# Dealing three PSUM banks by when a unit begins, in the attention stage of a gated cross-attention and feed-forward layer

## The chip, the cores and the metric

The kernel runs on one core of one Trainium2 chip. The metric is the device time of one execution in microseconds (us), taken as the median of several runs. One further execution was recorded by the hardware profiler. All times inside that execution are counted from its first instruction.

## The reference, cut to what matters

`x` is 8 x 100 tokens of width 1024, `ctx_512` the context of which 100 tokens per batch item take part (the causal mask hides the rest). Of the functions below, `bitlinear` is the feed-forward product with quantised activations and weights.

```python
def _L0_xattn_ref(q, latent_kv, Wq, Wkv_expand, Wout):      # 16 heads of 64
    qp = q @ Wq.T
    kv = latent_kv @ Wkv_expand.T
    k, v = jnp.split(kv, 2, axis=-1)
    ...
    scores = jnp.einsum('bhqd,bhkd->bhqk', qh, kh) * inv_sqrt_d
    scores = jnp.where(causal, scores, jnp.finfo(scores.dtype).min)
    attn = jax.nn.softmax(scores, axis=-1)
    out = jnp.einsum('bhqk,bhkd->bhqd', attn, vh)
    ...
    return out @ Wout.T

def activation_quant(x):
    scale = 127.0 / jnp.clip(jnp.max(jnp.abs(x), axis=-1, keepdims=True), EPS, None)
    return jnp.clip(jnp.round(x * scale), -128.0, 127.0) / scale

def weight_quant(w):
    scale = 1.0 / jnp.clip(jnp.mean(jnp.abs(w)), EPS, None)
    return jnp.clip(jnp.round(w * scale), -1.0, 1.0) / scale

x = x + jnp.tanh(g_xattn[0]) * _L0_xattn_ref(_layernorm(x), ctx_512, Wq, Wkv_expand, Wout)
x = x + jnp.tanh(g_ffn[0]) * _L0_ffn_ref(_layernorm(x), w1, w2)   # bitlinear, gelu, bitlinear
```

## The kernel before

The program is written out by hand, engine by engine, with a semaphore for each kind of event. Five instruction streams run beside each other: PE (TensorE matmuls), DVE (VectorE), ACT (ScalarE), POOL (GpSimd) and SP (the queue that issues the DMAs). Each executes its stream in the order in which the code writes it, so an instruction that waits holds up all that stands behind it on its engine.

The stages are: the first layer norm and the transposes of x (0 to 46 us), the attention (52 to 229 us), the output projection with the second layer norm (to 290 us), and the two feed-forward products. Beside the attention the two weight matrices of the feed-forward part are loaded in tiles of 128 x 1024 through four staging buffers: first their magnitudes are summed (`abs_tile`, ACT, L633, and `sum_tile`, DVE, L907), then the first matrix is rounded by POOL (`round_tile`, L519) and turned to signs or clipped, the odd tiles by ACT (`sign_tile`, L621), the even ones by DVE (`clip_tile`, L901). POOL's rounding of tile t waits for the sign or clip of tile t - 4. The second matrix goes the same way later; its scale is summed by DVE at L914 and spread by a small matmul of PE (L1278).

The attention is a loop of 32 **slots**: slot s handles head s % 2 of head pair s // 4 for one half of the batch. Every engine walks through the same slots. For each of the 8 head pairs c there are six projection **units**. Those of pair 0 come ahead of the loop; those of c from 1 to 6 are spread over the slots 4(c-1) to 4(c-1)+3 by the table `slot_units`, one pair ahead of their use, and those of pair 7 over slots 24 to 28:

- K0 and K1 in the first of the four slots (L1213, copied out of PSUM by ACT in `copy_unit`, L614),
- Q0 and Q1 (`split_product`, L1187: 24 matmuls each, copied by ACT at L616). Q0 begins in the first slot with 6 of its 24 matmuls (`part_of_q`), goes on with 18 in the second, where Q1 also does its first 3; the other 21 of Q1 are in the third slot,
- V0 and V1 in the fourth (L1219, copied by DVE in `copy_v`, L895).

Beside these stand 14 units M in the loop, one for each remaining 128-row piece of Wq and Wout: DVE finds the largest magnitude of each row of a piece (`largest`, L808 to L810), PE spreads these over the partitions with one small matmul (L1210), and DVE searches the peak in the result (`find_peak`, L816). Its peak is the scale by which ACT (`split_hi`, L605) and DVE (`split_lo`, L833) split the piece into two half-precision parts. Table `job_slot` says in which slot each M stands; slots 12, 16, 20 and 24 have both an M and K0, K1. One unit S (L1278) spreads the first weight scale.

All units share three PSUM banks. Before the change a unit's bank is its number in the order in which units end (`NUMBER`, L229), modulo 3, and a unit waits until the unit three numbers earlier has been copied out:

```python
u = NUMBER[c, kind, half]
if u >= 3 and 0 in ks:
    unit_copied(pe, unit_order[u - 3])
```

In a slot PE does, in this order: `scores` of two heads in every even slot (L1240 adds the mask, L1246 the products; it waits until the exponentials of the two slots before are done), the slot's units (`project`), the first part of Q0, `turn_p` (L1256), and `weigh_v` in the even slots (L1269). ACT does the exponentials (L665, four per slot, waiting for the minima), the sign steps L621, the copies of K and Q, the copy of the turned probabilities (L680, waits for `turn_p` and `weigh_v`), the copy of the weighted values (L686), `split_hi`, and `abs_tile`. DVE does the reciprocals of the sums (L963), the minima over each row of scores (L970, one per slot), the clips L901, the low part of the weighted values (L955), `copy_v`, then the search and the largest magnitudes, `split_lo`, and `sum_tile`.

## Time and profile before

| what | us |
|---|---|
| median of 3 runs | 477.29 |
| the three runs | 476.95, 477.29, 480.47 |
| the profiled execution's own time | 479.97 |
| its span, first to last instruction | 478.2 |
| PE busy in the span | 434.2 |
| DVE, ACT, POOL busy | 285.4, 261.7, 155.7 |

The span is what the rows count in; the profiled execution's own time holds 1.8 us that lie around it. A timeline row gives the start, the duration and, in brackets, how long the engine sat idle before it and what ended the wait. PE's durations are modelled and overlap the next instruction's start, so the distance between starts is the pace.

### The profile page before, as it was taken

The page shows a single profiled execution, that of the slowest core. Times are in us where ns is not written, and L with a number is a line of the kernel's source. Part 1 is how long each engine was busy: PE and PEld are TensorE (multiplying, and loading weights), DVE is VectorE, ACT ScalarE, POOL GpSimd, SP SyncE. Part 2 cuts the span into 40 slices and gives each one's busy share as a digit, 9 for nine tenths or more (in the row PEclk, how much of TensorE's full clock was granted, in tenths as well). Part 3 has the DMA queues.
Part 4 walks back from the last instruction along what each step waited for, and adds up shares of the span by engine and source line. Part 5 has one row for each costly group of instructions (what it writes and reads, how often), then busy time and mean ns, then how long its engine had stood idle before and what let it go on. Part 6 is the DMA issues. An engine that isn't in the chain of part 4 may idle for free.

```text
span 478.2 us, 7997 instructions
## 1 busy us (share of the span) xinstructions
PE 434.2 (91%) x2934; PEld 265.4 (55%) x2934; DVE 285.4 (60%) x577; ACT 261.7 (55%) x584; POOL 155.7 (33%) x145
## 2 busy tenths in 40 slices
PE   0676989999898989899999999999998999999996
PEld 0355565757575756576656665455543456655553
DVE  2586676677868898864223843879896584122111
ACT  3464667777657777867367883677676540000000
POOL 1202011020238787851000002488658760000000
PEclk9996999999999999899999999999998999999999
DMA  7960286888419878579659733449987984100111
GB/s 226 297 258 2 86 287 248 286 293 320 155 45 365 301 244 325 183 242 374 227 192 336 237 116 133 151 145 251 225 208 213 259 136 91 56 35 34 41 49 37
DMA packets 51751, 92.18 MB, mean 193 GB/s; under 512 B 29664, under 2 KB 31712, under 8 KB 51584
## 3 DMA queue, kind: packets, MB, share of 16 engines
q1 hardware_dynamic: 51712, 91.67, 60.2%
q8 instruction: 24, 0.39, 0.3%
q14 instruction: 15, 0.12, 0.1%
HBM read 81.82 MB, written 3.28 MB: 178 GB/s over the span
## 4 chain that ended last, share of the span: by engine, by line
PE 59%; DVE 18%; ACT 7%; DMA 5%; issue 5%; POOL 4%; SPq 1%; ACTq 0%; POOLq 0%; DVEq 0%
PE pair L1187 23%; PE pair L1391 18%; PE pair L1219 5%; PE pair L1354 4%; DMA region_c<-ctx_t 3%; PE bank L1269 2%; DVE region_w L833 2%; ACT region_q L665 2%; DVE h_part L1066 2%; DVE wm L808 2%; POOL region_i L519 2%; ACT region_aw L734 2%; POOL region_i L539 2%; DMA region_aw<-region_c 2%; DVE region_w L901 1%
## 5 line engine op out<-in xcount | busy, mean ns | idle before, releaser
L1354 PE MATMUL pair<-region_w,region_q 128*128 128x512 fp8e4 (+1 forms) x448 | 89.7, 384 | 1.3 <-ACT region_aw L734 1.1
L519 POOL TENSOR_SCALAR region_i<-stage,wtot 128x1024 int16<-128x1024 f32 x64 | 74.4, 1172 | 47.4 <-DVE region_w L901 26.2
L1187 PE MATMUL pair<-region_x,region_w 128*128 128x400 f16 x384 | 71.8, 342 | 7.0 <-ACT region_h L614 4.6
L555 POOL TENSOR_TENSOR region_q<-region_q,srcp 100x400 f32<-100x400 f32 x32 | 38.2, 1194 | 110.1 <-DVE srcp L963 110.1
L1187 PE MATMUL pair<-region_aw 128*128 128x400 f16 x384 | 66.8, 333 | 0.0
L1354 PEld LDWEIGHTS pair<-region_w,region_q 128*128 128x128 bf16 (+1 forms) x448 | 39.3, 99 | 48.3 <-issue 2.6
L1187 PEld LDWEIGHTS pair<-region_x,region_w 128*128 128x128 f16 x384 | 37.0, 100 | 38.1 <-ACT region_h L614 8.3
L1187 PEld LDWEIGHTS pair<-region_aw 128*128 128x128 f16 x384 | 37.2, 98 | 26.3
L633 ACT ACTIVATE region_i<-stage 128x1024 bf16<-128x1024 f32 x45 | 47.7, 1060 | 4.7 <-DMA stage<-w 2.8
L1155 DVE TENSOR_TENSOR region_q<-pair,region_q 128x384 f32<-128x384 f32 (+1 forms) x16 | 9.2, 574 | 60.3 <-PE pair L1391 58.2
L1391 PE MATMUL pair<-region_aw,region_w 128*128 128x416 bf16 x256 | 45.2, 339 | 0.0
L1391 PE MATMUL pair<-region_h,region_w 128*128 128x384 bf16 x256 | 42.8, 326 | 0.0
L1066 DVE TENSOR_REDUCE h_part<-region_aw 128x1 f32<-128x1024 f32 x25 | 30.3, 1213 | 17.5 <-ACT region_aw L734 17.5
L1213 PE MATMUL pair<-region_c,region_w 128*128 128x400 f32 x64 | 26.2, 557 | 16.0 <-DMA region_c<-ctx_t 16.0
L1391 PEld LDWEIGHTS pair<-region_aw,region_w 128*128 128x128 fp8e4 x256 | 25.0, 98 | 19.9
L734 ACT ACTIVATE region_aw<-pair,row 128x1024 f32<-128x1024 f32 x25 | 27.8, 1111 | 13.3 <-PE pair L1354 13.3
L539 POOL TENSOR_SCALAR region_i<-region_aw,row 128x1024 int16<-128x1024 f32 x25 | 30.9, 1246 | 11.7 <-DVE region_c L1103 5.5
L621 ACT ACTIVATE region_w<-region_i 128x1024 fp8e4<-128x1024 int16 x32 | 33.6, 1062 | 1.6 <-POOL region_i L519 1.6
L1391 PEld LDWEIGHTS pair<-region_h,region_w 128*128 128x128 fp8e4 x256 | 24.9, 98 | 16.2 <-issue 0.4
L665 ACT ACTIVATE region_q<-pair,least 100x100 f32<-100x100 f32 x64 | 21.2, 345 | 15.8 <-DVE least L970 15.8
L1219 PE MATMUL pair<-region_w,region_c 128*100 128x128 f32 x256 | 29.7, 274 | 0.0
L1219 PEld LDWEIGHTS pair<-region_w,region_c 128*100 128x100 f32 x256 | 28.2, 167 | 0.7
(158 smaller groups left out, 648.4 us busy)
## 6 DMA issues: line engine op xcount, KB each, us to landing
stage<-w SPq DMA_DIRECT2D x120, 512.0 KB, 4.7
region_w<-wq SPq DMA_DIRECT2D x8, 512.0 KB, 4.5
region_w<-wout SPq DMA_DIRECT2D x8, 512.0 KB, 5.5
region_w<-x_tok SPq DMA_DIRECT2D x8, 400.0 KB
region_x<-x_t SPq DMA_DIRECT2D x4, 800.0 KB, 6.9
region_w<-wkv SPq DMA_DIRECT2D x8, 256.0 KB, 4.5
out_t<-region_q SPq DMA_DIRECT2D x8, 208.0 KB, 1.9
out_t<-region_q SPq DMA_DIRECT2D x8, 192.0 KB, 1.9
```

The lines of the kernel that those rows point to most:

```text
L519: nc.gpsimd.tensor_scalar(wint[:, int_slot(t), :], stage_tile(n), wtot[:, p // 2, 2:3], 0.0, ALU.mult, ALU.add).then_inc(w_int, 1)
L539: nc.gpsimd.tensor_scalar(hint[:, c % 2], h_rows[:, t % 2, c, :], row[:, 8, t:t + 1], 0.0, ALU.mult, ALU.add).then_inc(h_int, 1)
L555: nc.gpsimd.tensor_tensor(sm[:, g % NSM], sm[:, g % NSM], srcp[:, g % 2, :].to_broadcast([S, HB, S]), ALU.mult).then_inc(normed, 1)
L621: nc.scalar.activation(quantised_tile(t), wint[:, int_slot(t), :].rearrange("p (k m) -> p k m", k=KC), ACT.Sign, saturate=False).then_inc( ...
L633: nc.scalar.activation(wint[:, 0, :].bitcast(BF16), stage_tile(n), ACT.Abs, accum_out=wsum[:, p // 2, i:i + 1]).then_inc(abs_done, 1)
L665: last = nc.scalar.activation(sm[:, s % NSM, b, :], bank[3 + s % 2][0:S, b * S:(b + 1) * S], ACT.Exp, bias=least[:, s % 2, b:b + 1], scale ...
L734: nc.scalar.activation(h_rows[:, t % 2, c, :], pair[i % 2][:, :], ACT.Gelu, scale=row[:, 6, t:t + 1])\
L1066: last = nc.vector.tensor_reduce(h_part[:, t % 2, c:c + 1], h_rows[:, t % 2, c, :], AX.X, ALU.max, apply_absolute_value=True)
L1187: last = nc.tensor.matmul(out, wk[a], xk[b], start=(k == first and n == 0), stop=(k == final and n == 2))
L1219: last = nc.tensor.matmul(bank[u % 3][0:S, b * P:(b + 1) * P], ctx_sb[:, k, n * S:(n + 1) * S], w[:, LC + k, :], start=(k == 0), stop=(k = ...
L1354: last = nc.tensor.matmul(out[g * REST:g * REST + w, :], x, w1_q[:, j:j + 4, kk, :], start=(kk == 0), stop=(kk == KC - 1))
L1391: last = nc.tensor.matmul(bank[(2 + u) % 4][:, 0:(CUT, WIDE)[half]], w2_q[:, o, kk, :], hq[half][:, kk, :], start=(kk == 0), stop=(kk == F ...
```

## The change

Five edits:

- Banks are dealt in the order in which units *begin* (`BANK`), and a unit waits for the unit that held its bank before (`LAST_IN`). Q0, which begins one slot before it ends, so no longer follows K0 in K0's bank.
- An M that stands ahead of a Q is held back and put inside the Q: behind the first two k of what that Q does in the slot (6 matmuls).
- An M in a slot that begins with K0 goes between K0 and K1.
- DVE takes the minima of both heads in the even slot, right behind each other, and none in the odd slot.
- ACT copies K and Q ahead of the slot's sign steps instead of behind them.

```diff
         for s, job in job_slot.items():
-            slot_units[s + 1] = [(job, "M", 0)] + slot_units.get(s + 1, [])
+            units = slot_units.get(s + 1, [])
+            lead = [u for u in units[:1] if u[1] == "K"]
+            slot_units[s + 1] = lead + [(job, "M", 0)] + units[len(lead):]
...
         NUMBER = {u: n for n, u in enumerate(unit_order)}
+        begun = []
+        for s in sorted(slot_units):
+            begun += sorted((u for u in slot_units[s] if u not in begun), key=lambda u: (u[1] != "M" or s < 0, NUMBER[u]))
+            begun += [u for (at, u), ks in part_of_q.items() if at == s and u not in begun]
+        BANK = {u: n % 3 for n, u in enumerate(begun)}
+        LAST_IN = dict(zip(begun[3:], begun))
...
+                for unit in slot_units.get(s, []):
+                    if unit[1] in "KQ":
+                        copy_unit(*unit)
                 for t in tiles_rounded(s - 1):
                     if not by_dve(t):
                         sign_tile(t)
-                for unit in slot_units.get(s, []):
-                    if unit[1] in "KQ":
-                        copy_unit(*unit)
...
-                dve.wait_ge(scores_done, s + 1)
-                nc.vector.tensor_reduce(least[:, s % 2, :],
-                                        bank[3 + s % 2][0:S, 0:HALF].rearrange("p (b k) -> p b k", b=HB),
-                                        AX.X, ALU.min).then_inc(min_done, 1)
+                for g in (s, s + 1) if s % 2 == 0 else ():
+                    dve.wait_ge(scores_done, g + 1)
+                    nc.vector.tensor_reduce(least[:, g % 2, :],
+                                            bank[3 + g % 2][0:S, 0:HALF].rearrange("p (b k) -> p b k", b=HB),
+                                            AX.X, ALU.min).then_inc(min_done, 1)
...
-                u = NUMBER[c, kind, half]
-                if u >= 3 and 0 in ks:
-                    unit_copied(pe, unit_order[u - 3])
+                out = bank[BANK[c, kind, half]]
+                if (c, kind, half) in LAST_IN and 0 in ks:
+                    unit_copied(pe, LAST_IN[c, kind, half])
...
+                held = []
                 for unit in slot_units.get(s, []):
-                    project(*unit, part_of_q.get((s, unit), range(KC)))
+                    ks = part_of_q.get((s, unit), range(KC))
+                    if unit[1] == "M" and unit is not slot_units[s][-1] \
+                            and slot_units[s][slot_units[s].index(unit) + 1][1] == "Q":
+                        held.append(unit)
+                    elif held:
+                        project(*unit, ks[:2])
+                        project(*held.pop())
+                        project(*unit, ks[2:])
+                    else:
+                        project(*unit, ks)
```

**PE, slots 16 and 17.** From the end of the scores of slot 16 to the end of Q0 in slot 17. pair0 holds two of the three banks and pair1 the third; region_c with region_w2 is a K, region_d an M, region_x a Q. Before:

```order
L1210 MATMUL pair1<-region_d 128x128
L1213 MATMUL pair0<-region_c,region_w2 128x400 x4
L1187 MATMUL pair0<-region_x,region_w2 128x400 x6
L1256 MATMUL bank5<-ident,region_q 100x100 x4
L1269 MATMUL bank7<-region_q,region_h 64x100 x8
L1210 MATMUL pair1<-region_d 128x128
L1187 MATMUL pair0<-region_x,region_w2 128x400 x18
```

And now, where L1213, L1187, L1210, L1256 and L1269 have become L1222, L1196, L1219, L1265 and L1278:

```order
L1222 MATMUL pair0<-region_c,region_w2 128x400 x2
L1219 MATMUL pair1<-region_d 128x128
L1222 MATMUL pair0<-region_c,region_w2 128x400 x2
L1196 MATMUL pair1<-region_x,region_w2 128x400 x6
L1265 MATMUL bank5<-ident,region_q 100x100 x4
L1278 MATMUL bank7<-region_q,region_h 64x100 x8
L1196 MATMUL pair1<-region_x,region_w2 128x400 x6
L1219 MATMUL pair0<-region_d 128x128
L1196 MATMUL pair1<-region_x,region_w2 128x400 x12
```

The first M has moved between K0 and K1, the second into Q0; Q0 has left K0's bank (pair0) for that of the first M (pair1).

**DVE, from the copies of V in slot 15 to the peak search in slot 16.** least is the minima, wg the peak. Before:

```order
L895 COPY region_h<-pair 100x512 x2
L808 TENSOR_REDUCE wm<-region_w 128x1
L801 TENSOR_SCALAR wm<-wm 128x1
L802 TENSOR_SCALAR wm<-wm 128x1
L810 TENSOR_SCALAR region_d<-ident_b,wm 128x128
L833 SCALAR_TENSOR_TENSOR region_w<-region_w,ws 128x1024
L963 RECIPROCAL srcp<-ssum 100x4
L970 TENSOR_REDUCE least<-pair 100x4
L901 TENSOR_SCALAR region_w<-region_i 128x1024 x2
L816 TENSOR_REDUCE wg<-pair 128x1
```

And now, with L833, L963, L970, L901 and L816 as L841, L971, L979, L909 and L824:

```order
L841 SCALAR_TENSOR_TENSOR region_w<-region_w,ws 128x1024
L971 RECIPROCAL srcp<-ssum 100x4
L979 TENSOR_REDUCE least<-pair 100x4
L979 TENSOR_REDUCE least<-bank 100x4
L909 TENSOR_SCALAR region_w<-region_i 128x1024 x2
L824 TENSOR_REDUCE wg<-pair 128x1
```

A second minimum, that of slot 17, now stands ahead of the clips and of the peak search of slot 16.

**ACT, slots 18 and 19, first rows.** region_q,ssum is an exponential, region_w<-region_i a sign step, region_h<-pair a copy of Q1. Before:

```order
L665 ACTIVATE region_q,ssum<-pair,least 100x100 x4
L621 ACTIVATE region_w<-region_i 128x1024 x2
L616 ACTIVATE region_h<-pair,wi 128x400
L680 COPY region_q<-bank 100x400
L686 ACTIVATE region_aw<-bank,ws 128x400
L605 ACTIVATE region_w<-region_w,ws 128x1024
L665 ACTIVATE region_q,ssum<-bank,least 100x100 x4
```

And now, with L665, L616, L621, L680, L686 and L605 as L673, L624, L629, L688, L694 and L613:

```order
L673 ACTIVATE region_q,ssum<-pair,least 100x100 x4
L624 ACTIVATE region_h<-pair,wi 128x400
L629 ACTIVATE region_w<-region_i 128x1024 x2
L688 COPY region_q<-bank 100x400
L694 ACTIVATE region_aw<-bank,ws 128x400
L613 ACTIVATE region_w<-region_w,ws 128x1024
L673 ACTIVATE region_q,ssum<-bank,least 100x100 x4
```

The two sign steps have moved behind the copy of Q1, which waits for PE.

## Rows read from the trace of the kernel before

**Rows 1.** Busy time by engine, from the attention's end to the feed-forward part (x instructions).

```profile
229.00:290.00 61.00, 61.00 (x404) 37.31 (x400) 24.60 (x64) 41.08 (x69) 4.97 (x6) 1.00 0.62 214
```

**Rows 2.** Who PE waited for, 53 to 229 us: total, times, longest.

```profile
PE pair L1240 <- ACT region_q L665: 5.4, 6, 1.5
PE pair L1187 <- ACT region_h L614: 4.6, 4, 1.6
PE pair L1210 <- DVE region_d L810: 3.8, 5, 1.1
```

**Rows 3.** Timeline of PE, slot 20.

```profile
162.53 0.33 PE L1240 MATMUL pair<-region_m,ident_b 100*100 100x400 bf16 x1
...
165.01 0.22 PE L1210 MATMUL pair<-region_d 128*128 128x128 bf16 x1 [1.10 <-DVE region_d L810]
165.14 2.92 PE L1213 MATMUL pair<-region_c,region_w 128*128 128x400 f32 x8
169.44 1.19 PE L1187 MATMUL pair<-region_x,region_w 128*128 128x400 f16 x6 [1.38 <-ACT region_h L614]
```

**Rows 4.** Timeline of DVE, slot 20: minimum and peak search.

```profile
166.06 0.55 DVE L970 TENSOR_REDUCE least<-pair 100x4 f32<-100x400 f32 x1
...
167.72 0.29 DVE L816 TENSOR_REDUCE wg<-pair 128x1 f32<-128x128 f32 x1
```

**Rows 5.** Timeline of DVE and PE, slot 12.

```profile
120.70 0.28 DVE L816 TENSOR_REDUCE wg<-pair 128x1 f32<-128x128 f32 x1
...
122.67 1.19 PE L1187 MATMUL pair<-region_x,region_w 128*128 128x400 f16 x6 [1.56 <-ACT region_h L614]
```

**Rows 6.** Timeline of PE, DVE and ACT, slots 24 to 26.

```profile
191.63 1.19 PE L1187 MATMUL pair<-region_x,region_w 128*128 128x400 f16 x6
...
197.50 0.34 PE L1240 MATMUL pair<-region_m,ident_b 100*100 100x400 bf16 x1 [1.52 <-ACT region_q L665]
...
191.29 0.29 DVE L816 TENSOR_REDUCE wg<-pair 128x1 f32<-128x128 f32 x1
...
194.50 0.60 ACT L686 ACTIVATE region_aw<-bank,ws 128x400 f16<-128x400 f32 x1
195.94 0.34 ACT L665 ACTIVATE region_q<-bank,least 100x100 f32<-100x100 f32 x1 [0.84 <-DVE least L970]
```

**Rows 7.** Timeline of ACT and PE, slots 3 and 4.

```profile
69.76 0.34 ACT L665 ACTIVATE region_q<-bank,least 100x100 f32<-100x100 f32 x1 [0.69 <-DVE least L970]
...
71.32 0.34 PE L1240 MATMUL pair<-region_m,ident_b 100*100 100x400 bf16 x1 [1.15 <-ACT region_q L665]
```

**Rows 8.** Timeline of ACT, slots 18 and 19.

```profile
155.72 2.01 ACT L621 ACTIVATE region_w<-region_i 128x1024 fp8e4<-128x1024 int16 x2
157.61 0.60 ACT L616 ACTIVATE region_h<-pair,wi 128x400 f32<-128x400 f32 x1
158.78 0.49 ACT L680 COPY region_q<-bank 100x400 f32<-100x400 f32 x1 [0.57 <-PE bank L1269]
...
160.70 0.34 ACT L665 ACTIVATE region_q<-bank,least 100x100 f32<-100x100 f32 x1
```

**Rows 9.** Timeline of PE, slots 25 and 26, and a window's granted clock (after POOL).

```profile
193.94 1.70 PE L1187 MATMUL pair<-region_x,region_w 128*128 128x400 f16 x9
...
198.82 3.08 PE L1187 MATMUL pair<-region_x,region_w 128*128 128x400 f16 x9
...
200.00:202.00 2.00, 2.00 (x8) 1.10 (x7) 2.00 (x2) 2.00 (x9) 2.00 (x3) 0.50 0.93 266
```

**Rows 10.** One line's instructions, L833: durations in ns, minimum, median and maximum.

```profile
L833 DVE SCALAR_TENSOR_TENSOR region_w<-region_w,ws x8: 1274/1280/1286, 30.5 to 188.3; 128x1024 f16<-128x1024 f32 x8
L833 DVE SCALAR_TENSOR_TENSOR region_aw<-region_w,ws,region_aw x8: 1267/1862/3542, 123.0 to 201.8; 128x1024 f16<-128x1024 f32 x8
```

**Rows 11.** Timeline of DVE and PE, the second weight scale.

```profile
283.24 0.19 DVE L914 TENSOR_REDUCE wtot<-wsum 128x1 f32<-128x32 f32 x1 [1.78 <-ACT region_i L633]
...
285.24 0.33 PE L1278 MATMUL bank<-wtot,ones 128*128 128x1 f32 x2
```

More of the change, by code:

```diff
@@ L610, in copy_unit @@
                     act.wait_ge(scores_done, 4 * (c - 1))
-                src = bank[NUMBER[c, kind, half] % 3][:, 0:HALF]
+                src = bank[BANK[c, kind, half]][:, 0:HALF]
                 t = slice(half * HALF, (half + 1) * HALF)
@@ L814, in find_peak @@
                 projected(dve, unit)
-                src = bank[NUMBER[unit] % 3][:, 0:count * P].rearrange("p (r m) -> p r m", r=count)
+                src = bank[BANK[unit]][:, 0:count * P].rearrange("p (r m) -> p r m", r=count)
                 nc.vector.tensor_reduce(wg[:, first:first + count], src, AX.X, ALU.max).then_inc(peak_found, 1)
@@ L921, in finish_scale @@
                     dve.wait_ge(tot_done, 1)
-                src = bank[NUMBER[SUM_W1] % 3 if w == 0 else 5]
+                src = bank[BANK[SUM_W1] if w == 0 else 5]
                 link(nc.vector.tensor_scalar(wtot[:, w, 1:2], src[:, 0:1], 1.0 / (F * H), Q_EPS,
@@ L1206, in project @@
                     if c == NJOB:
-                        last = nc.tensor.matmul(bank[u % 3][:, 0:2 * P], ones[:], region_d[:, 0:2 * P],
+                        last = nc.tensor.matmul(out[:, 0:2 * P], ones[:], region_d[:, 0:2 * P],
                                                 start=True, stop=True)
                     else:
-                        last = nc.tensor.matmul(bank[u % 3][:, 0:P], ones_b, peaks_b, start=True, stop=True)
+                        last = nc.tensor.matmul(out[:, 0:P], ones_b, peaks_b, start=True, stop=True)
                 elif kind == "K":
                     for k in range(LC):
-                        last = nc.tensor.matmul(bank[u % 3][:, 0:HALF], w[:, k, :], ctx_sb[:, k, t],
+                        last = nc.tensor.matmul(out[:, 0:HALF], w[:, k, :], ctx_sb[:, k, t],
                                                 start=(k == 0), stop=(k == LC - 1))
@@ L1218, in project @@
                         for k in range(LC):
-                            last = nc.tensor.matmul(bank[u % 3][0:S, b * P:(b + 1) * P],
+                            last = nc.tensor.matmul(out[0:S, b * P:(b + 1) * P],
                                                     ctx_sb[:, k, n * S:(n + 1) * S], w[:, LC + k, :],
@@ L1225, in project @@
                         pe.wait_ge(xn_lo, KC * (half + 1))
-                    last = split_product(bank[u % 3][:, 0:HALF], wq_p[:, c % 2], xn_T[:, :, :, t], ks, 0, KC - 1)
+                    last = split_product(out[:, 0:HALF], wq_p[:, c % 2], xn_T[:, :, :, t], ks, 0, KC - 1)
                 if KC - 1 in ks:
@@ L1276, in total @@
                 pe.wait_ge(sums_done, w + 1)
-                out = bank[NUMBER[SUM_W1] % 3 if w == 0 else 5]
+                out = bank[BANK[SUM_W1] if w == 0 else 5]
                 return nc.tensor.matmul(out[:, 0:1], ones[:], wtot[:, w, 0:1], start=True, stop=True)
```

4 lines of the change are left out of this document (2 added, 2 removed).

## The prediction

> **What bounds the kernel now.** I read the busy times by window first, then who waited for whom on PE, then the timelines of PE, DVE and ACT through single slots. From 229 to 290 us PE is busy for the whole 61.00 us [rows 1], and what follows starts when it is through; so what the attention gains reaches the end, unless something else is then late (rival C). Inside the attention, 53 to 229 us, PE sits idle for three reasons that matter: the scores wait for an exponential (5.4 us, 6 times), Q0 waits for ACT's copy of K0, whose bank it takes (4.6 us, 4 times), and M waits for DVE's largest magnitudes (3.8 us, 5 times) [rows 2]. That is 13.8 us, the most that the five edits could take away there. No other engine bounds the stage as a whole, but DVE comes close in the slots that hold an M beside K0 and K1 (12, 16, 20, 24), and that decides what is left of the gain.
>
> **The change part by part.** No matmul, copy or minimum is added or dropped, so the whole effect is in waits. PE, DVE and ACT are followed below in the time of the slot before the change; what was gained in earlier slots comes off in addition.
>
> *K slots 16 and 20.* Slot 20 stands for both; slot 16 shows the same waits, 1.10 and 1.38. Before: the scores start at 162.53 and M waits 1.10 us until 165.01, so they had ended at 163.91; K0 and K1 run for 2.92 us from 165.14; Q0 waits another 1.38 us and starts at 169.44 [rows 3]. Now K0 needs no M and starts at 163.91, M finds its magnitudes ready, K1 ends near 163.91 + 2.92 + 0.1 = 166.9. But Q0 is not free then. In the new dealing its bank was held by the M just made, so it waits for DVE's peak search instead of ACT's copy. That search starts at 167.72 and takes 0.29 [rows 4]; ahead of it there now stands a second minimum. One takes 0.55 [rows 4]; back to back I count 0.5. So the search ends at 168.0 + 0.5 = 168.5, and Q0 starts at about 168.55 instead of 169.44: 0.9 us gained, twice: -1.8. Of the 2.5 us of waiting a good 1.6 stays, under another name.
>
> *K slot 12.* Search at 120.70 + 0.28 + 0.5 = 121.5; Q0 started at 122.67 [rows 5]: -1.2. DVE has no clips in this slot, which is why it gains more.
>
> *K slots 24 to 26.* Here Q0 shared M's bank already: search ended at 191.29 + 0.29 = 191.58, Q0 started at 191.63 [rows 6]. The second minimum makes it 0.5 later, and a copy of V that waits for ACT (below) 0.15 more: +0.65. But the next scores wait 1.52 us until 197.50 for an exponential, which started at 195.94, 0.84 us late, for the odd minimum; ACT was free soon after 194.50 + 0.5 [rows 6]. The odd minimum is now done long before. The exponential starts at 195.0 + 0.65 = 195.65 instead of 195.94, so the scores come 0.3 earlier: -0.3 over the three slots, and PE's wait there shrinks from 1.52 to about 0.55.
>
> *Slot 4.* The exponential of slot 3 waits 0.69 us for its minimum, and the scores wait 1.15 for it [rows 7]. The minimum was done a slot earlier now: -0.7. The other scores that wait (slots 6, 8, 10, 12) wait for ACT behind `weigh_v`, two copies and `abs_tile`, not for a minimum; they keep theirs, 5.4 - 1.15 - 1.52 = 2.7 us in four waits [rows 2, 6, 7].
>
> *Slot 8 and the rest.* Of the 4.6 us behind K0's copy, 1.56 and twice 1.38 are named [rows 2, 3, 5]; the fourth is 0.3, and Q0 there now follows a V of the slot before: -0.3. M inside Q comes 6 matmuls later, 1.0 to 1.2 us [rows 3], so a late magnitude no longer holds PE, and its peak comes as much later to DVE, which in those slots is occupied until about then; I count it at nothing, with 0.3 us either way.
>
> *ACT's order.* In slots 18 and 22 two sign steps ran from 155.72 until Q1's copy at 157.61 [rows 8], in time that ACT would otherwise have waited for Q1. Now ACT waits for PE until about 157.5, copies until 158.0, and does the signs until 158.0 + 1.9 = 159.9. The copy of the turned probabilities started at 158.78, so all behind it, the exponential of slot 19 at 160.70 too, comes 1.1 us later and starts at 161.8. Scores that wait start 1.56 us after the start of their exponential [rows 6, 7], so those of slot 20 start at 163.4 instead of 162.53 [rows 3, 8]: 0.9 us of new waiting. It is hidden by the search: K1 then ends at 166.9 + 0.9 = 167.8, still ahead of 168.5. If the search came 0.7 us earlier, this cover would begin to go, and the edit would cost up to 0.9 in each of slots 20 and 24.
>
> *The clock.* After the wait of 1.52 us PE fell to a granted clock of 0.50, which is the lower level of 1.2 GHz, and nine matmuls of Q0 took 3.08 us against 1.70 before the wait [rows 9]. That cost 1.4 us. Bounds: nothing changes (0), or the fall goes away with the shorter wait (-1.4); a new one elsewhere would be +1.4. Slot 20 had two waits of 1.10 and 1.38 without a fall, so a wait of 0.55 is nearer to no fall: I take -1.4, less surely than the rest.
>
> Sum: -1.8 - 1.2 - 0.3 - 0.7 - 0.3 = -4.3 in waits, -1.4 in clock: -5.7 us. The profiled execution would go from 479.97 to 474.3. It stands 2.7 us above the median of the runs; taken from the median, 477.29 - 5.7 = 471.6.
>
> A rule speaks against the second half of this. In DVE's chain to the search stands one L833, which reads two operands from SBUF; in the K slots it is one of the eight region_w rows, and all took 1.27 to 1.29 us. The eight region_aw rows, which often stand beside POOL's rounding, reach 3.54 [rows 10]. The Trainium skill (SBUF — State Buffer, "Who interferes with whom") has it that a VectorE instruction with two SBUF inputs contends with a GpSimd instruction that reads SBUF, that the first to start holds the port for its whole length, and that reductions take no part. By that the moved minima are harmless, but a rounding that slides onto L833 is not; the rows agree so far as both lengths occur. What it would do here is rival D.
>
> **The rivals.** *A, the signs bite:* the search is earlier than I reckon, and slots 20 and 24 pay the 0.9 each with the clock as it was: -4.3 + 1.8 = -2.5, 474.8. For it: ACT runs without a gap from 158.78 on [rows 8]. Against: the search has one minimum more ahead of it. *B, the fall of the clock stays:* 477.29 - 4.3 = 473.0. *C, given back at the second scale:* PE needs the sum of the second matrix at 285.24, and DVE has it at 283.24 + 0.19 [rows 11], 1.8 us earlier. If the loads set that pace, any gain beyond 1.8 is lost: 475.5. For it: the sum waited for ACT's last magnitudes, and these for loads. Against: the loads wait for staging buffers, which the same ACT steps free, so they start earlier too. *D, slower:* the signs come up to 2.3 us later (155.72 to 158.0), POOL's rounding waits for them and slides onto L833 in slots 16, 20 and 24, where it holds up the search. Price: 3.54 - 1.28 = 2.3 each, 6.8 in all: 477.29 - 4.3 + 6.8 = 479.8. It decides from 4.3 / 3 = 1.45 us each. For it: the lengths in [rows 10]. Against: the wait of one L833 would have to span two of POOL's steps, and slot 16 comes before the first late pair of signs. *E, the change does not do what it says:* Q0 only trades one late unit for another, and slots 12, 16 and 20 give nothing: -4.3 + 3.0 = -1.3, 476.0. For it: slot 24, where that bank order was there already and Q0 waits for the search. *F, more:* the scores' other four waits, 2.7 us, go as well, -5.7 - 2.7, 468.9. Against: nothing on ACT is taken out of their way.
>
> **How the numbers follow.** Forecast 0.36, A 0.15, B 0.20, C 0.09, D 0.07, E 0.07, F 0.06. A measurement of this kernel tells about 1% from no change, 4.8 us, so faster means under 472.5: most of the forecast, F, and a little of B, which lies 0.5 above, 0.44. Slower by over 1% means over 482.1, which only a D with more than these three slots reaches: 0.05. Within 1%: 0.51. The range goes from a little below F, 468.0, to 476.5, which takes in A, B, C and E and leaves out D and the tails, under 2 in 10. The likeliest case alone is 470.5 to 472.5.
>
> **What would show it.** In the new trace Q0 of slots 12, 16, 20 should wait for the peak search (L824) and no longer for the copy of K0 (L622), by 0.7 to 1.6 us; M (L1219) should hardly wait; Q0 of slot 8 should not wait; the scores of slots 20 and 24 should wait about 0.9 for an exponential, which they did not before, and those of slot 26 about 0.5; those of slots 6 to 12 should keep their waits. The granted clock should stay at 1.00 around slot 26. PE should still be fully busy in the 61 us after the attention. I am wrong if Q0 in slots 16 and 20 starts well after the search has ended, if L833 lengthens there, or if PE idles before the second scale.

## The result and the profile after

The changed kernel took 476.18 us (median of 22 runs, 473.75 to 479.22), the kernel before, timed beside it, 477.99 (22 runs). The ratio is 0.9958 with a 95% interval of 0.994 to 0.9977: 2.0 us faster, where 5.7 were forecast. The direction was right and the size was not. A ratio of 1 lies outside the interval, but the gain of 0.4% is under the 1% that the prediction took as the least that a measurement tells.

The profiled execution of the changed kernel has a span of 477.3 us (before: 478.2). First who PE waited for, 53 to 229 us, the view of [rows 2]:

```profile
PE pair L1196 <- DVE wg L824: 7.8, 4, 2.7
PE pair L1249 <- ACT region_q L673: 5.2, 9, 0.8
```

The waits of Q0 for the copy of K0 and of M for the largest magnitudes are gone, as forecast. Q0 now waits for the peak search in their place, and for 7.8 us over slots 12, 16, 20 and 24; the forecast had 0.7 to 1.6 us in each of the first three. The timeline of PE, from slots 4, 12, 16, 20, 24 and 26, answers to [rows 3, 5, 6, 7]:

```profile
69.84 0.34 PE L1249 MATMUL pair<-region_m,ident_b 100*100 100x400 bf16 x1 [0.36 <-ACT region_q L673]
...
119.99 1.19 PE L1196 MATMUL pair<-region_x,region_w 128*128 128x400 f16 x6 [1.46 <-DVE wg L824]
...
143.60 2.18 PE L1196 MATMUL pair<-region_x,region_w 128*128 128x400 f16 x6 [2.67 <-DVE wg L824]
...
162.45 0.34 PE L1249 MATMUL pair<-region_m,ident_b 100*100 100x400 bf16 x1 [0.69 <-ACT region_q L673]
168.65 1.19 PE L1196 MATMUL pair<-region_x,region_w 128*128 128x400 f16 x6 [1.81 <-DVE wg L824]
...
192.10 1.19 PE L1196 MATMUL pair<-region_x,region_w 128*128 128x400 f16 x6 [1.82 <-DVE wg L824]
...
197.01 0.34 PE L1249 MATMUL pair<-region_m,ident_b 100*100 100x400 bf16 x1 [0.56 <-ACT region_q L673]
```

Read these starts against those of before: Q0 of slot 12 went from 122.67 to 119.99 [rows 5], of slot 20 from 169.44 to 168.65 [rows 3], of slot 24 from 191.63 to 192.10 [rows 6]. 2.7 us ahead in slot 12, 0.8 in slot 20, 0.5 behind in slot 24 (0.6 of it was there at the attention's start, 45.08 against 45.69): the gain was made early and lost again in the K slots.

The timeline of DVE in slot 20 says why; it answers to [rows 4]:

```profile
163.86 1.28 DVE L841 SCALAR_TENSOR_TENSOR region_w<-region_w,ws 128x1024 f16<-128x1024 f32 x1
165.05 0.17 DVE L971 RECIPROCAL srcp<-ssum 100x4 f32<-100x4 f32 x1
165.14 0.54 DVE L979 TENSOR_REDUCE least<-pair 100x4 f32<-100x400 f32 x1
165.60 0.56 DVE L979 TENSOR_REDUCE least<-bank 100x4 f32<-100x400 f32 x1
166.08 2.31 DVE L909 TENSOR_SCALAR region_w<-region_i 128x1024 fp8e4<-128x1024 int16 x2
168.32 0.28 DVE L824 TENSOR_REDUCE wg<-pair 128x1 f32<-128x128 f32 x1
```

The second minimum cost 0.46, as counted. But the two clips behind it (L909) took 2.31 us. Before they stood at 1.29 in the same slot, as this row of the timeline of the kernel before shows:

```profile
166.52 1.29 DVE L901 TENSOR_SCALAR region_w<-region_i 128x1024 fp8e4<-128x1024 int16 x2
```

Beside them runs POOL. Its timeline in slot 20, first of the changed kernel:

```profile
165.31 0.85 POOL L563 TENSOR_TENSOR region_q<-region_q,srcp 100x400 f32<-100x400 f32 x1 [1.77 <-DVE srcp L971]
166.13 1.12 POOL L527 TENSOR_SCALAR region_i<-stage,wtot 128x1024 int16<-128x1024 f32 x1
```

and of the kernel before:

```profile
166.23 2.29 POOL L555 TENSOR_TENSOR region_q<-region_q,srcp 100x400 f32<-100x400 f32 x1 [2.83 <-DVE srcp L963]
168.50 2.21 POOL L519 TENSOR_SCALAR region_i<-stage,wtot 128x1024 int16<-128x1024 f32 x2
```

POOL's normalisation waits for the reciprocal (L971, before L963) that stands ahead of DVE's minima, so both engines start from the same instruction. Before, DVE needed one minimum and came to its clips while POOL was still in its normalisation; the clips ran at full pace and the normalisation stretched from 0.85 to 2.29. Now DVE needs two minima, POOL is through with its normalisation and starts a rounding within 0.05 us of the first clip, and it is the clips that stretch. The Trainium skill (SBUF — State Buffer, "Who interferes with whom") says that a `tensor_scalar` of VectorE can take the port pair that it shares with GpSimd, and that whoever issues first keeps it for the whole instruction while the other blocks. The rows agree that one of the two waits for about an instruction: the pair of clips lost 1.02 us to a rounding of 1.12.

The clock fell as well, in another place. A table by window (PE, its weight loads, DVE, ACT, POOL busy; then the granted clock):

```profile
142.00:144.00 2.00, 0.40 (x2) 0.22 (x3) 1.96 (x6) 1.81 (x4) 1.29 (x2) 0.90 1.00 375
144.00:146.00 2.00, 2.00 (x9) 1.15 (x8) 1.90 (x5) 0.00 (x0) 0.33 (x1) 0.50 0.98 317
146.00:148.00 2.00, 2.00 (x22) 1.43 (x21) 1.51 (x3) 0.32 (x1) 0.99 (x1) 0.75 1.01 402
229.00:290.00 61.00, 61.00 (x395) 36.95 (x394) 25.23 (x67) 40.53 (x67) 4.96 (x6) 1.00 0.60 210
```

Behind the wait of 2.67 us the grant goes to 0.50, the level of 1.2 GHz, and Q0's six matmuls take 2.18 instead of 1.19 us. From this Q0 to the scores of slot 20 it takes 162.45 - 143.60 = 18.85 us; e1 below, with the same wait of 0.69 at its end and no fall, takes 160.34 - 143.09 = 17.25, so the fall cost 1.6. The fall after slot 26 [rows 9] is not there any more. This execution is one of the slower ones (479.09 us), and its mean granted clock of 0.982 is the lowest of the 22 runs; their median is 0.988, that of e1's runs 0.9875. So it is not known how many of the other runs fall in slot 16. The last row answers to [rows 1]: PE is busy for all of the 61 us behind the attention. The one row of ACT in slot 18 that matters, beside [rows 8], is

```profile
158.99 0.48 ACT L688 COPY region_q<-bank 100x400 f32<-100x400 f32 x1
```

which stands 0.2 later than before [rows 8], although Q0 of slot 16 was 2.5 us ahead (143.60 against 146.13) and the clock then took only 1.6 of that. Measured against PE it is 0.2 + 2.5 - 1.6 = 1.1 later, the 1.1 that was forecast for the late signs; they reach the scores of slots 20 and 24 as 0.69 us each.

### The profile page after: what moved, and what is told of

It reads as the page before. It is cut to its first block, busy times and chain, and to the rows that moved or that the text cites. A ratio compares the mean times of both kernels' runs of the same rounds, so it can differ in the third digit from the quotient of the medians.

```text
span 477.3 us, 7997 instructions
## 1 busy us (share of the span) xinstructions
PE 434.0 (91%) x2934; PEld 265.2 (56%) x2934; DVE 281.3 (59%) x577; ACT 260.2 (55%) x584; POOL 148.9 (31%) x145
## 4 chain that ended last, share of the span: by engine, by line
PE 60%; DVE 13%; DMA 8%; ACT 7%; issue 5%; POOL 4%; SPq 2%; ACTq 0%; POOLq 0%; DVEq 0%
PE pair L1196 23%; PE pair L1400 18%; PE pair L1363 4%; PE pair L1228 3%; DMA region_c<-ctx_t 3%; POOL region_i L527 2%; PE bank L1278 2%; PE pair L1222 2%; DVE region_w L909 2%; DMA stage<-w 2%; ACT region_aw L742 2%; PE pair L1255 2%; DMA region_aw<-region_c 2%; DMA region_w<-wout 1%; ACT region_q L673 1%
## 5 line engine op out<-in xcount | busy, mean ns | idle before, releaser
L1196 PE MATMUL pair<-region_x,region_w 128*128 128x400 f16 x384 | 72.1, 341 | 10.1 <-DVE wg L824 7.8
L1196 PE MATMUL pair<-region_aw 128*128 128x400 f16 x384 | 66.8, 333 | 0.0
L563 POOL TENSOR_TENSOR region_q<-region_q,srcp 100x400 f32<-100x400 f32 x32 | 31.5, 983 | 107.0 <-DVE srcp L971 107.0
L1196 PEld LDWEIGHTS pair<-region_x,region_w 128*128 128x128 f16 x384 | 36.2, 99 | 40.7 <-DVE wg L824 10.3
L1196 PEld LDWEIGHTS pair<-region_aw 128*128 128x128 f16 x384 | 37.2, 98 | 26.3
L1222 PE MATMUL pair<-region_c,region_w 128*128 128x400 f32 x64 | 26.5, 557 | 15.9 <-DMA region_c<-ctx_t 15.9
L629 ACT ACTIVATE region_w<-region_i 128x1024 fp8e4<-128x1024 int16 x32 | 33.7, 1065 | 1.8 <-POOL region_i L527 1.8
L673 ACT ACTIVATE region_q<-pair,least 100x100 f32<-100x100 f32 x64 | 21.1, 345 | 15.1 <-DVE least L979 15.1
```

The costliest lines, as they stand in the source:

```text
L563: nc.gpsimd.tensor_tensor(sm[:, g % NSM], sm[:, g % NSM], srcp[:, g % 2, :].to_broadcast([S, HB, S]), ALU.mult).then_inc(normed, 1)
L629: nc.scalar.activation(quantised_tile(t), wint[:, int_slot(t), :].rearrange("p (k m) -> p k m", k=KC), ACT.Sign, saturate=False).then_inc( ...
L1196: last = nc.tensor.matmul(out, wk[a], xk[b], start=(k == first and n == 0), stop=(k == final and n == 2))
L1222: last = nc.tensor.matmul(out[:, 0:HALF], w[:, k, :], ctx_sb[:, k, t], start=(k == 0), stop=(k == LC - 1))
```

## The experiments

Each of e1 to e12 was timed in five rounds beside the kernel before; e1 to e4, e5 to e8 and e9 to e12 share its runs. Gains are one less the ratio, times the median of before in the same comparison (478.0 to 479.4 us).

| run | ratio | 95% interval | gain, us |
|---|---|---|---|
| the changed kernel | 0.9958 | 0.994 to 0.9977 | 2.0 |
| e1, minimum behind clips | 0.9888 | 0.986 to 0.9916 | 5.4 |
| e2, search first | 0.9847 | 0.9817 to 0.9878 | 7.3 |
| e3, search and signs first | 0.9812 | 0.9784 to 0.984 | 9.0 |
| e4, signs first | 0.9996 | 0.9972 to 1.0021 | 0.2 |
| e5, odd minimum back | 0.9903 | 0.987 to 0.9936 | 4.7 |
| e6, banks alone | 0.9914 | 0.9888 to 0.9941 | 4.1 |
| e7, minima alone | 0.9986 | 0.9963 to 1.001 | 0.7 |
| e8, copies alone | 0.9966 | 0.9945 to 0.9987 | 1.6 |
| e9, rounding held | 0.9878 | 0.9843 to 0.9912 | 5.8 |
| e10, search between, signs first | 0.983 | 0.9796 to 0.9864 | 8.1 |
| e11, search between, copies first | 0.9834 | 0.9796 to 0.9872 | 7.9 |
| e12, as e3 with M ahead | 0.9824 | 0.9785 to 0.9863 | 8.4 |

The theory: the second minimum lets POOL's rounding start beside DVE's clips, the clips take 1.0 us more in each of slots 16, 20 and 24, and the search and Q0 behind them come as much later, in slot 16 with a fall of the clock. The rivals: the minimum costs by its own length; the late signs of ACT set the pace; the new bank order only swaps one late unit for another.

**e1: the same instructions, in another order.** The second minimum goes behind the clips.

```diff
-                for g in (s, s + 1) if s % 2 == 0 else ():
+                for g in (s,) if s % 2 == 0 else ():
                     dve.wait_ge(scores_done, g + 1)
                     nc.vector.tensor_reduce(least[:, g % 2, :],
...
                 for t in tiles_rounded(s - 1):
                     if by_dve(t):
                         clip_tile(t)
+                for g in (s + 1,) if s % 2 == 0 else ():
+                    dve.wait_ge(scores_done, g + 1)
+                    nc.vector.tensor_reduce(least[:, g % 2, :],
...
```

> The second minimum of an even slot goes behind the clips; the same instructions stand ahead of the peak search. Theory (the minimum lets POOL's rounding take the port ahead of the clips): the pair of clips in slots 16, 20 and 24 takes 1.3 us again, not 2.3; the search ends and Q0 starts about 1.0 earlier there than in the changed kernel; the wait of Q0 in slot 16 falls from 2.67 to about 1.7, with no fall of the clock behind it: -2.0 - 3 x 0.9 - 1.6, about 6 us faster than the kernel before (4.5 if a fall stays). Rival 1 (the minimum costs by being there, whatever its place): clips and Q0 as in the changed kernel, 2 us faster than before. Rival 2 (the late sign steps set the pace of slots 20 and 24): gain in slot 16 alone, 3 us faster.

Measured: 5.4 us faster than before. The timeline of DVE in slot 16:

```profile
140.61 0.54 DVE L979 TENSOR_REDUCE least<-pair 100x4 f32<-100x400 f32 x1
141.07 1.28 DVE L909 TENSOR_SCALAR region_w<-region_i 128x1024 fp8e4<-128x1024 int16 x2
142.27 0.57 DVE L987 TENSOR_REDUCE least<-bank 100x4 f32<-100x400 f32 x1
142.75 0.28 DVE L824 TENSOR_REDUCE wg<-pair 128x1 f32<-128x128 f32 x1
```

The clips are at 1.28, Q0's waits at 1.64, 0.78 and 0.78, and the clock stays at 1.00 there. What stands ahead of the search is the same as in the changed kernel, so the minimum's own length is not the cost; its place is. Signs that set the pace of slots 20 and 24 would have left those waits as they were.

**e9: nothing moved on DVE, POOL held back.** The sharper test of the same theory.

```diff
+                clips = [t for t in tiles_rounded(s - 1) if by_dve(t)]
+                if s in (16, 20, 24) and clips:
+                    quantised(pool, clips[-1])
                 for n in tiles_of.get(s, []):
                     if n // NTILE % 2 == 1:
                         round_tile(n)
```

> The changed kernel, no instruction moved on DVE; in slots 16, 20 and 24 POOL's rounding also waits until DVE's clips of the slot are through. Theory (the rounding, by starting beside the clips, holds them): clips at 1.3 us, search and Q0 1.0 earlier in each of the three slots, Q0's wait in slot 16 about 1.65 and no fall of the clock there: 4.5 to 6 us faster than before, as the run with the minimum behind the clips. Rival (the clips are slow for their place behind two minima, or for POOL's norm): clips at 2.3, 2 us faster than before.

Measured: 5.8 us faster than before. DVE in slot 20, with both minima ahead of the clips:

```profile
163.10 0.55 DVE L982 TENSOR_REDUCE least<-pair 100x4 f32<-100x400 f32 x1
163.56 0.57 DVE L982 TENSOR_REDUCE least<-bank 100x4 f32<-100x400 f32 x1
164.04 1.29 DVE L912 TENSOR_SCALAR region_w<-region_i 128x1024 fp8e4<-128x1024 int16 x2
165.24 0.29 DVE L827 TENSOR_REDUCE wg<-pair 128x1 f32<-128x128 f32 x1
```

and POOL there:

```profile
163.27 0.85 POOL L563 TENSOR_TENSOR region_q<-region_q,srcp 100x400 f32<-100x400 f32 x1 [1.76 <-DVE srcp L974]
165.43 2.22 POOL L527 TENSOR_SCALAR region_i<-stage,wtot 128x1024 int16<-128x1024 f32 x2 [1.30 <-DVE region_w L912]
```

With the same order on DVE and the rounding held for 1.3 us, the clips are at 1.29 again, Q0 waits 1.64, 0.78 and 0.78, and the whole gain of e1 is there. It is the rounding, and neither the place behind two minima nor the normalisation. Holding POOL back has a price of its own: DVE waits 0.94 us for a late rounding in slot 25, a clip takes 3.54 there (191.06), and the scores of slot 28 wait 0.70 us for an exponential, which they do not in e1.

**e5 to e8: the change in its parts.** e5 is the changed kernel without the edit of the minima, e6 without that and without the edit of ACT; e7 and e8 are the kernel before with one edit. The edit of e5, which e6 shares and e7 makes the other way round:

```diff
-                for g in (s, s + 1) if s % 2 == 0 else ():
-                    dve.wait_ge(scores_done, g + 1)
...
+                dve.wait_ge(scores_done, s + 1)
...
```

The edit of e4 below, which e6 shares and e8 makes the other way round:

```diff
-                for unit in slot_units.get(s, []):
-                    if unit[1] in "KQ":
-                        copy_unit(*unit)
                 for t in tiles_rounded(s - 1):
                     if not by_dve(t):
                         sign_tile(t)
+                for unit in slot_units.get(s, []):
+                    if unit[1] in "KQ":
+                        copy_unit(*unit)
```

> The changed kernel with the second minimum back in the odd slot. Theory: the clips take 1.3 us in slots 16, 20 and 24, and the search ends 1.5 earlier there than in the changed kernel (0.5 for the minimum, 1.0 for the clips); Q0 waits about 1.2 in slot 16 and 0.3 in slots 20 and 24, and no clock falls in slot 16: -2.0 - 4.5 - 1.6, but the scores of slots 4 and 26 wait 1.15 and 1.5 again, +1.7, perhaps with a fall of the clock behind slot 26 as in the kernel before (+1.4): 5 to 6.5 us faster than before. Rival (the minimum is worth its place in the even slot): slower than the changed kernel, under 2 us faster than before.

> The kernel before with the dealing of banks and the two moves of M alone. Theory: as the run with the odd minimum back, but the scores of slots 20 and 24 do not wait 0.69; the search then ends after K1, so Q0 waits as much longer: 5 to 7 us faster than before, within 1 us of that run. Rival (the bank order only trades one late unit for another): under 2 us faster than before.

> The kernel before with both minima in the even slot alone. Theory: the pair of clips takes 2.3 us in slots 16, 20 and 24 here too. The search is 1.5 later, which holds Q0 in slot 24 (+1.5), and hardly in slots 16 and 20, where Q0 waits for K0's copy; slots 4 and 26 gain 0.8 and 0.9: 0 to 2 us faster than before, the latter if the fall of the clock behind slot 26 goes. Rival (the clips lengthen only with the new place of M): clips at 1.3, 2 to 3.5 us faster.

> The kernel before with ACT's copies ahead of its sign steps alone. Theory: K0's copy no longer stands behind a sign step of 1.07 us in slots 16 and 20, so Q0 starts up to 1.0 earlier there (-2.0), and the late signs make the scores of slots 20 and 24 wait 0.7 to 0.9 (+1.6): within 1 us of before. Rival (late signs keep POOL's rounding back and with it the clips): 1.5 us or more slower.

Measured: 4.7, 4.1, 0.7 and 1.6 us faster than before. In e5 the clips are at 1.28 to 1.29, and Q0's waits are those expected:

```profile
144.60 1.19 PE L1195 MATMUL pair<-region_x,region_w 128*128 128x400 f16 x6 [1.17 <-DVE wg L824]
...
166.56 1.19 PE L1195 MATMUL pair<-region_x,region_w 128*128 128x400 f16 x6 [0.32 <-DVE wg L824]
...
194.98 0.34 PE L1248 MATMUL pair<-region_m,ident_b 100*100 100x400 bf16 x1 [1.51 <-ACT region_q L673]
204.64 0.34 PE L1248 MATMUL pair<-region_m,ident_b 100*100 100x400 bf16 x1 [1.44 <-ACT region_q L673]
```

The scores of slot 4 wait 1.79 in this profile where 1.15 was expected, with a fall of the clock behind it (0.50 from 74 to 76 us); it is of e5's slowest run, 4.5 us above their median. The 1.44 in slot 28 was not expected either. ACT's exponential stands there behind the odd minimum of slot 27, and that minimum behind an L841 of 3.23 us, as the timeline of DVE in e5 shows:

```profile
199.27 3.23 DVE L841 SCALAR_TENSOR_TENSOR region_aw<-region_w,ws,region_aw 128x1024 f16<-128x1024 f32 x1
202.42 0.17 DVE L971 RECIPROCAL srcp<-ssum 100x4 f32<-100x4 f32 x1
202.51 0.54 DVE L978 TENSOR_REDUCE least<-bank 100x4 f32<-100x400 f32 x1
```

From the scores of slot 26 to those of slot 28 e5 takes 204.64 - 194.98 = 9.66 us with this wait and without a fall of the clock. The kernel before takes 207.22 - 197.50 = 9.72 with the fall [rows 9] and without the wait, the changed kernel 205.24 - 197.01 = 8.23 with neither:

```profile
207.22 0.33 PE L1240 MATMUL pair<-region_m,ident_b 100*100 100x400 bf16 x1
```

```profile
205.24 0.34 PE L1249 MATMUL pair<-region_m,ident_b 100*100 100x400 bf16 x1
```

In the kernel before, too, the exponential of slot 27 waited for this minimum:

```profile
205.61 0.34 ACT L665 ACTIVATE region_q<-bank,least 100x100 f32<-100x100 f32 x1 [1.14 <-DVE least L970]
```

Scores that wait start about 1.56 us behind their exponential [rows 6, 7], here at 207.17, and PE came to them at 207.22. So the fall after slot 26 cost nothing that this wait would not have cost. e8, without the fall, takes 204.62 - 194.96 = 9.66 as well, and e7, with the edit of the minima alone, 206.23 - 198.00 = 8.23.

e5 came in just below its range of 5 to 6.5, and e6, with an interval that overlaps that of e5, below its range of 5 to 7. The profile of e6 is of a run at 480.64 us, 5.5 above their median. In it the clips meet POOL's roundings without a second minimum: a pair of roundings, late by a load, reaches into those of slot 20:

```profile
160.60 3.48 POOL L527 TENSOR_SCALAR region_i<-stage,wtot 128x1024 int16<-128x1024 f32 x2 [0.55 <-DMA stage<-w]
```

```profile
163.64 4.42 DVE L909 TENSOR_SCALAR region_w<-region_i 128x1024 fp8e4<-128x1024 int16 x2
```

Q0 of slot 20 waits 4.30 us there and the clock falls (0.50 from 168 to 172 us); in slots 16 and 24 the clips take 1.29 and 1.28 and Q0 waits 1.16. How often this happens is not known.

In e7 the clips stretch without the new banks:

```profile
166.56 2.32 DVE L901 TENSOR_SCALAR region_w<-region_i 128x1024 fp8e4<-128x1024 int16 x2
```

and as Q0 of slots 16 and 20 waits for the copy of K0 there, only slot 24 pays for it (a wait of 1.52 for the search); that eats what slots 4 and 26 gain. e8 gained a little more than the 1 us expected: Q0's waits for K0's copy in slots 16 and 20 fell from 1.38 to 0.43 each, the scores of slots 20 and 24 waited 0.69 each, and the scores of slot 28 waited 1.44, as in e5. Its theory had left out that M, which waited 1.10 us in slots 20 and 24, no longer waits behind these later scores.

So the banks alone are worth more than all five edits together (4.1 against 2.0, with intervals that just touch). The edit of the minima gains 0.7 on the kernel before, which its interval does not tell from nothing, and loses 2.7 once Q0 stands behind the search (e5 against the changed kernel). The rival that the bank order swaps one late unit for another is out.

**e4: the signs first, minima and search as changed.** The edit is shown above.

> The changed kernel with ACT's sign steps ahead of the copies again; minima and search as in the changed kernel. Theory: the scores of slots 20 and 24 no longer wait 0.69, but the search holds Q0, so the time stays within 0.7 us of the changed kernel (2 us faster than before); the clips stay at 2.3. Rival (the late signs are what puts POOL's rounding beside the clips): clips at 1.3, Q0 1 us earlier in slots 20 and 24, 4 to 5 us faster than before.

Measured: 0.2 us faster than before, so 1.8 slower than the changed kernel, with intervals that overlap a little; neither theory had that. The scores of slots 20 and 24 no longer wait, and Q0 waits so much longer: 2.67, 2.68 and 2.67, the search's time as before. So far the first theory holds. But there are two falls of the clock in the attention of its profile where the changed kernel has one, the second in slot 20:

```profile
142.00:144.00 2.00, 2.00 (x20) 1.63 (x20) 1.90 (x5) 0.00 (x0) 0.00 (x0) 0.50 0.99 401
144.00:146.00 2.00, 2.00 (x16) 1.02 (x13) 1.28 (x4) 1.38 (x5) 1.57 (x2) 0.66 1.04 408
...
166.00:168.00 2.00, 1.96 (x6) 0.94 (x7) 1.88 (x7) 0.23 (x1) 0.76 (x1) 0.50 0.94 357
168.00:170.00 2.00, 2.00 (x22) 1.57 (x21) 1.94 (x4) 0.00 (x0) 0.55 (x1) 0.68 0.68 253
```

One fall cost 1.6 us in the profile of the changed kernel, which would account for the difference. The mean granted clock of the runs fits: 0.972 to 0.982 in all twelve runs of e4, 0.982 to 0.993 in the 22 of the changed kernel. Where the clock falls in the runs without a profile is not known.

**e2 and e3: the search ahead of the clips** in slots 12, 16, 20 and 24; e3 also has ACT's signs first.

```diff
+                if s - 1 in job_slot and s % 4 == 0:
+                    scale(job_slot[s - 1])
                 for t in tiles_rounded(s - 1):
                     if by_dve(t):
                         clip_tile(t)
...
-                if s - 1 in job_slot:
+                if s - 1 in job_slot and not (s % 4 == 0):
                     scale(job_slot[s - 1])
```

> In slots 12, 16, 20 and 24 the peak search stands right behind the two minima, ahead of the clips. Theory: Q0 is released before K1 has ended, so its waits of 1.5, 2.7, 1.8 and 1.8 us shrink to under 0.4 each, and the fall of the clock in slot 16 goes: -2.0 - 6 - 1.6, up to 9.5 us faster than before; the clips may stay at 2.3 and cost nothing. Rival (late clips hold POOL's rounding and that holds DVE's next steps, so the scores and M wait instead): 2 to 5 us faster.

> As the run with the search first, and ACT's sign steps ahead of the copies of K and Q again. Theory: with the search out of the way the 0.69 us that the scores of slots 20 and 24 wait for an exponential lie open, so this gives another 1.4: up to 11 us faster than before. Rival (the copies ahead of the signs are worth having, since K0's and K1's banks come free sooner): 0.5 to 1.5 slower than the run with the search first.

Measured: 7.3 and 9.0 us faster than before. e2 lies between its two ranges, and e3 stays 2 us short of its 11. In e2 Q0 still waits 0.79 us in slot 12 and 0.44 in slot 16; in slots 20 and 24, where the scores wait 0.69, it does not. Neither profile has a fall of the clock in the attention. Who PE waited for in e3, 53 to 229 us:

```profile
PE pair L1251 <- ACT region_q L673: 3.6, 6, 0.8
PE pair L1198 <- DVE wg L824: 2.1, 4, 0.8
PE pair L1221 <- DVE region_d L818: 1.8, 4, 0.5
```

The clips still take 1.80 in e3, beside a rounding that starts 0.46 us ahead of them (137.86 against 138.32 in slot 16). Q0 does not wait for them, but the next M does: its magnitudes stand right behind them on DVE, and PE waits 0.43 us for these (142.06), less than the 0.5 by which the clips are stretched. The 1.4 us that the signs were expected to lay open came only in part: the scores wait 1.7 less than in e2, Q0 and M wait 1.6 more. From the scores of slot 6 to the last `weigh_v` (80.28 to 218.86 and 78.55 to 217.31) the two take 138.6 and 138.8, the same; their medians differ by 2.2 with overlapping intervals. What e3's profile has in hand, it has before the attention. So whether signs first is worth anything here stays open.

**e10 to e12: more, and less, on top of e3.** e10 and e11 put the search between the two minima; e12 undoes the place of M.

```diff
-                for g in (s, s + 1) if s % 2 == 0 else ():
+                for g in (s,) if s % 2 == 0 else ():
...
+                if s - 1 in job_slot and s % 4 == 0:
+                    scale(job_slot[s - 1])
+                for g in (s + 1,) if s % 2 == 0 else ():
...
```

```diff
-            lead = [u for u in units[:1] if u[1] == "K"]
+            lead = []
```

> The search between the two minima, ahead of the clips, and ACT's signs first. Theory: the search ends 0.5 earlier than in the run with search and signs first, so Q0's waits of 0.79 and three times 0.44 shrink to 0.3 and 0; the waits of M of 0.43 and 0.47 stay: about 1.8 faster than that run, 10 to 11.5 us faster than before. Rival (the rounding then holds the clips longer and M waits as much more): the same time as that run, 8 to 9.5.

> The same with ACT's copies first. Theory: the scores of slots 20 and 24 wait 0.69 again and M in return less, as between the two runs with the search first, whose attention took the same time but for its start: within 0.5 us of the run with the signs first. Rival (the medians of those two runs, 2.2 us apart, show a true cost of the copies): 2 us slower than the run with the signs first.

> The run with search and signs first, but M of slots 12, 16, 20 and 24 ahead of K0 again, not between K0 and K1. Theory (the new place of M is worth the 1.1 us that it waited, once the search does not cover it): M waits about 1.1 in slots 16, 20 and 24, K1 ends as much later, Q0 no longer waits 0.44: 0.7 each, 2 us slower than that run, 6.5 to 7.5 us faster than before. Rival (the place of M is worth nothing, the banks do it all): within 0.5 us of that run.

Measured: 8.1, 7.9 and 8.4 us faster than before. In e10 Q0 of slots 16, 20 and 24 no longer waits, but M does, 0.91 us where it was 0.43:

```profile
144.93 0.22 PE L1226 MATMUL pair<-region_d 128*128 128x128 bf16 x1 [0.91 <-DVE region_d L818]
```

So the rival for e10 had the time, but not the reason: the clips take 1.81 as they did (1.80), and PE only comes earlier to the next wait on the same chain of DVE. e11 equals e10, as its theory had it. For e12 the intervals hold both answers; its loss of 2 us did not show. e2, e3, e10, e11 and e12 beat both kernels, and among these five the intervals overlap; e1 and e9 beat both as well.

## Why the prediction was wrong

The step that failed is the one on the K slots: "ahead of it there now stands a second minimum. One takes 0.55 [rows 4]; back to back I count 0.5. So the search ends at 168.0 + 0.5". The minimum took 0.46. What it moved was the start of the clips against POOL, and that cost 1.02 more, a term that the sum did not have; the search came 1.5 later, three times over. Of the 3.7 us between the forecast and the medians, 3 x 1.02 = 3.1 are this term; e1 and e9, which take it away, gain 3.4 and 3.8 more than the changed kernel. The rest of the step holds: Q0 starts right behind the search (168.32 + 0.28 against 168.65). The prediction had a rule for VectorE meeting POOL, but applied it only to L833, which has two operands in SBUF, and made that rival D, with chance 0.07. At 1.02 in each slot the cost also stays under the 1.45 from which D would have decided the direction. L841, as it is called now, stayed where it was:

```profile
L841 DVE SCALAR_TENSOR_TENSOR region_w<-region_w,ws x8: 1272/1279/1283, 30.1 to 187.3; 128x1024 f16<-128x1024 f32 x8
```

The same page of the Trainium skill names `tensor_scalar` too, two points further down. The clips are one, and they stood in the same chain to the search.

The second step that failed is the clock. In the profile it does not fall after slot 26 any more, as forecast, but in slot 16, behind the 2.67 us that the late search made; whether it does in most runs is not known. And the 1.4 us behind slot 26, which were gained, were not the clock's: e5 and e8 have no fall there and take as long as the kernel before, because of the odd minimum of slot 27. It is the edit of the minima that gave them; the forecast had looked at the minimum of slot 25 alone.

By segments of the profile, in us, from PE's starts above, [rows 3, 5, 6], and 146.13 for Q0 of slot 16 before (the last `weigh_v` stands at 228.36 before and at 226.56 after, each start of the attention at its first Q0, 45.69 and 45.08):

| from, to | forecast | measured |
|---|---|---|
| start, Q0 of slot 12 | -2.2 | -2.1 |
| to Q0 of slot 16 | -0.9 | +0.15 |
| to Q0 of slot 20 | -0.9 | +1.7 |
| to Q0 of slot 24 | +0.65 | +1.3 |
| to scores of slot 26 | -0.95 | -1.0 |
| to last `weigh_v` | -1.4 | -1.3 |

The first and the last two hold to 0.1, but not all for the forecast's reasons. The last is the minimum of slot 27 and not the clock. The first holds partly by luck: Q0 of slot 12 waited 1.46 us here, and 0.78 or 0.79 in e1, e4 and e9 with the same instructions ahead of this search, so it could have come 2.8 us earlier. The two after slot 12 miss by 1.05 and 2.6: a pair of clips, then a pair of clips and the clock's 1.6. The fourth misses by 0.6 only, though its clips stretch by 1.0 as well: the last copy of V, where DVE's chain to this search begins, came 0.25 earlier after Q0 of slot 20 (184.91 - 168.65 against 185.95 - 169.44), and the forecast had it 0.15 later.

Point by point, the rest: M and the copy of K0 hold PE no longer, and Q0 of slot 8 does not wait (right). Slot 4's wait fell from 1.15 to 0.36 (right, -0.7 forecast). Slots 6 to 12 keep 0.75, 0.59, 0.75 and 0.60 of the four waits of 2.7 (right). The scores of slots 20 and 24 wait 0.69 (0.9 forecast), and e4 shows them hidden behind the search (right in kind). The scores of slot 26 wait 0.56 (0.55 forecast). The second scale follows as before: PE's matmul there starts at 283.44 instead of 285.24 [rows 11], 1.8 earlier, as much as the last `weigh_v`. Rival C, by which gains beyond 1.8 are lost, is out: in e3 this matmul starts at 274.19. Rival E (476.0, a gain of 1.3) and C (475.5, 1.8) came nearest in time, for reasons that are not theirs: e6 shows that the banks do gain.

With the clips at their old length the total comes out near the forecast: e9 gains 5.8 us and e1 5.4, where 5.7 were forecast. Part by part it does not: from the scores of slot 16 to those of slot 24 e1 takes 1.2 us less than the kernel before (45.68 against 46.88), where 1.8 were forecast, and from there to the scores of slot 26 1.3 less (10.08 against 11.40), where it was 0.3.

## What to carry to other kernels

When an instruction is put ahead of others on VectorE, list everything of its chain that shares a port with GpSimd, not only the one kind that the eye is on, and look up what GpSimd will be doing when they now start: 0.5 us of delay can decide which of the two blocks. A unit whose release is the last step of a long chain on another engine should have that step placed ahead of work that can wait; with the search ahead of the clips the gain was 7.3 us, and 2.0 without. And an edit's worth depends on who waits: the second minimum was nearly harmless (e7) while Q0 of slots 16 and 20 waited for something else.

## What the runs showed of the hardware

- A pair of clips (int16 to fp8, 128 x 1024, one 0.66 us) takes 1.29 us alone and 2.31 beside a rounding of POOL that starts within 0.06 us of it, and 1.80 beside one that starts 0.46 ahead (e3); beside POOL's normalisation it takes 1.29, and that goes from 0.85 to 2.29. The recorded starts lie too close to tell which took the port first with the rounding. With the normalisation, POOL's started 0.3 us earlier and yet it was the one to wait, so the rule taken from the Trainium skill above, that whoever issues first keeps the port, does not fit these rows (spans on POOL are rough).
- The fall of the clock does not follow from the length of one wait. In the profiles it came behind waits of 1.52 (the kernel before), 1.79 (e5, slot 4) and 2.67 (the changed kernel and e4), but not behind 1.64 (e1 and e9), nor behind the third 2.67 of e4.
- In the feed-forward part the attention's gain is not kept whole in every profile. PE waits there for 2.2 us before, 3.0 in the changed kernel and 4.7 in e9; in all three an ACT step at 376.49, 375.62 and 372.16 stands 3.75, 3.79 and 5.86 us for a DMA, and behind it PE waits not at all, 0.15 and 2.21. How much of the gain this takes back in the medians was not tried.
